# Two graph-attention layers on eight cores: ScalarE instead of VectorE copies the turned rows out of PSUM

**Profiler page.** How to read it: one execution, slowest core, us unless ns; L and a number is a source line. 1 busy time by engine, 2 the same in 40 slices (tenths; PEclk the granted TensorE clock), 3 DMA queues, 4 the chain that set the end, 5 groups by cost and what they waited for, 6 DMA issues and landing times.

```text
span 524.6 us, 10645 instructions; the slowest of 8 cores (522.0 to 524.6 us)
## 1 busy us (share of the span) xinstructions
PE 456.0 (87%) x4059; PEld 375.1 (71%) x4059; DVE 466.5 (89%) x1247; ACT 327.0 (62%) x609; POOL 81.1 (15%) x118
## 2 busy tenths in 40 slices
PE   8887999789996799799797979797997979986588
PEld 8554658668785678678585858686886858886465
DVE  2999799999999999989998999999999966898984
ACT  0243598669858686767665676867766632447390
POOL 0164101011120101001010101010100000448300
PEclk9999999979998999979897989999898979999799
DMA  7749003526663645535353645555463310820001
GB/s 189 235 61 126 2 1 51 82 26 81 93 82 65 83 88 77 96 42 78 77 82 66 86 86 76 96 74 99 51 89 61 50 40 22 218 64 2 1 0 34
DMA packets 31443, 38.48 MB, mean 73 GB/s; under 512 B 1920, under 2 KB 22304, under 8 KB 31392
## 3 DMA queue, kind: packets, MB, share of 16 engines
q0 software_dynamic: 9360, 22.16, 31.3%
q1 hardware_dynamic: 21264, 14.69, 10.3%
q10 hardware_dynamic: 768, 0.95, 0.7%
HBM read 56.11 MB, written 3.83 MB: 114 GB/s over the span
## 4 chain that ended last, share of the span: by engine, by line
DVE 63%; PE 20%; ACT 8%; issue 6%; DMA 2%; POOL 0%; DVEq 0%; SPq 0%; ACTq 0%; POOLq 0%
DVE work L776 21%; DVE work L661 12%; PE acc L1134 5%; PE acc L1122 5%; PE acc L1248 3%; PE acc L224 3%; ACT hrow L388 2%; DMA work<-in_w 2%; DVE work L890 2%; DVE work L912 2%; DVE mix L794 2%; ACT work L445 2%; DVE hparts L655 1%; DVE rstd L608 1%; DVE stats L618 1%
## 5 line engine op out<-in xcount | busy, mean ns | idle before, releaser
L1122 PE MATMUL acc<-yv,work 128*128 128x258 f16 x1352 | 180.9, 283 | 35.2 <-DVE mix L805 35.2
L1134 PE MATMUL acc<-yv,work 128*128 128x257 f16 x1352 | 177.7, 281 | 5.5 <-DVE work L661 5.4
L1122 PEld LDWEIGHTS acc<-yv,work 128*128 128x128 f16 x1352 | 134.4, 100 | 60.9 <-DVE mix L805 38.3
L1134 PEld LDWEIGHTS acc<-yv,work 128*128 128x128 f16 x1352 | 135.2, 100 | 28.4 <-DVE work L661 6.3
L776 DVE SCALAR_TENSOR_TENSOR work<-work,kgcol 128x256 f32<-128x256 f32 x338 | 147.9, 479 | 6.1 <-ACT work L437 6.1
L437 ACT ACTIVATE work<-work,bcol 128x256 f32<-128x256 f32 x338 | 141.1, 494 | 2.3 <-DVE work L661 2.0
L661 DVE TENSOR_TENSOR work<-work 128x1280 f16<-128x1280 f32 (+1 forms) x65 | 99.8, 1535 | 12.4 <-ACT work L445 12.4
L445 ACT ACTIVATE work<-work 128x1280 f16<-128x1280 f32 (+1 forms) x65 | 84.7, 1303 | 34.0 <-PE acc L1134 21.2
L315 POOL DMA_DIRECT2D work<-in_strips x65 | 34.9, 538 | 317.9 <-PE acc L1134 160.8
L224 PE MATMUL acc<-whi,ht 128*128 128x512 f16 (+3 forms) x224 | 40.8, 273 | 5.1 <-DVE ht L644 3.3
L387 ACT ACTIVATE hparts<-xin,shift,rstd 128x256 f16<-128x256 f32 x26 | 15.4, 592 | 41.9 <-DVE shift L611 41.9
(11 more groups left out here) (152 smaller groups left out, 543.4 us busy)
## 6 DMA issues: line engine op xcount, KB each, us to landing
work<-in_strips POOLq DMA_DIRECT2D x52, 320.0 KB, 5.1
work<-in_strips POOLq DMA_DIRECT2D x13, 384.0 KB, 5.4
xin<-in_x SPq DMA_DIRECT2D x13, 256.0 KB, 4.6
work<-h_rows SPq DMA_DIRECT2D x2, 1536.0 KB, 12.2
h_rows<-hparts SPq DMA_DIRECT2D x13, 128.0 KB, 2.6
work<-in_x SPq DMA_DIRECT2D x2, 768.0 KB, 14.5
work<-in_x SPq DMA_DIRECT2D x1, 1280.0 KB, 16.1
h_rows<-whi SPq DMA_DIRECT2D x7, 128.0 KB, 3.4
```

What stands on the lines that cost most here:

```text
L1122: nc.tensor.matmul(bank_a(i)[:, 0:D + 2], a_ring[:, k % AR, j - a, c], yv[:, j, (Y_HI, Y_LO)[q], :], start=(j == 0 and q == 0), stop=(j == ...
L1134: mm = nc.tensor.matmul(bank_w(i)[:, 0:D + 1], x_ring[:, k % XR, q, j - a, c], yv[:, j, (V_HI, V_CROSS)[q], 0:D + 1], start=(j == 0 and q ...
```

**Old kernel.**

- time, median of 3 runs: 528.06 us (527.59 to 531.14)
- profiled execution, its time: 526.44 us
- its span, slowest core: 524.6 us (all cores 522.0 to 524.6)
- PE busy: 456.0 us (87%)
- DVE (VectorE) busy: 466.5 us (89%), x1247
- ACT (ScalarE) busy: 327.0 us (62%), x609
- POOL (GpSimd) busy: 81.1 us (15%)
- chain that ended last: DVE 63%, PE 20%, ACT 8%, issue 6%

**Computes.**

```
# N = 3327 nodes, D = 256; adj is N x N of zeros and ones
h = relu(layernorm(x))
x = x + L0(h)      # gates from adj @ h; e = where(adj, exp(-leaky_relu(s_left + s_right)), 0)
                   # sigmoid(gate_a * (e / sum(e)) @ (h @ W_sa) + gate_b * (adj @ (h @ W_gcnb) + b))
h = relu(layernorm(x))
x = x + L1(h)      # k = h @ edge_w; e = where(adj, k @ k.T, -big)
                   # (adj * softmax(h @ node_w) * softmax(e)) @ (h @ weight) + bias
```

**Change tried.** The 26 calls of `turn_copy` move from VectorE's program to ScalarE's, to the same iteration of the chunk loop, but there ahead of the statistics' end that VectorE had before it: ScalarE's copies stand behind the exponentials of the chunk. The pair behind the last strip but one stays behind that strip's mix, and the last pair of the score stage moves from n = NORM_AT - 1 of VectorE's loop to n = TURN_AT of ScalarE's.

```diff
+            def turn_copy(n):
+                act.wait_ge(turn_mm, n + 1)
+                nc.scalar.activation(ht[:, :, n * P:(n + 1) * P], tr16[n % 2][:, 0:4 * P].rearrange("p (q i) -> p q i", q=2 * KC),
+                                     ACT.Copy).then_inc(turn_out, 1)
...
                 if 2 <= k - 7 < S_GROUPS:
                     spread(k - 7)
+                if k % CPS == 2 and s >= 1:
+                    for i in tiles:
+                        turn_copy(i - UT)
...
                 gate_tanh(UT * s + u)
                 mix_tanh(UT * s + u)
+            for u in range(UT):
+                turn_copy(UT * (s - 1) + u)
...
                         norm(T - UT + u)
+                if n == TURN_AT:
+                    for u in range(UT):
+                        turn_copy(T - UT + u)
...
-            def turn_copy(n):
-
-                vec.wait_ge(turn_mm, n + 1)
-                v.tensor_copy(ht[:, :, n * P:(n + 1) * P], tr16[n % 2][:, 0:4 * P].rearrange("p (q i) -> p q i", q=2 * KC)).then_inc(turn_out, 1)
...
-                if k % CPS == 2 and s >= 1:
-                    for i in tiles:
-                        turn_copy(i - UT)
...
-            for u in range(UT):
-                turn_copy(UT * (s - 1) + u)
...
-                if n == NORM_AT - 1:
-                    for u in range(UT):
-                        turn_copy(T - UT + u)
```

**Effect.** Run time went up by 0.62%.

The changed kernel takes 531.85 us (median of 14 runs, 530.52 to 533.5) against 528.61 us before (median of 14 runs): a ratio of 1.0062, with a 95% interval of 1.0049 to 1.0074. It is some 3.3 us slower. A ratio in this document is taken over executions in the faster of the chip's two states and is not simply the quotient of the medians; where the two differ, both are given. The forecast was 528.3 us, with a range that ended at 530.0.

The account below looks back on a forecast made before the run. VectorE was 89% busy and 63% of the chain that ended last, but the loop's copies were taken to be off that chain. Terms 0 + 1.0 - 0.75 gave 0.3 us, hence 528.3 us, range 526.6 to 530.0.

Parts of the forecast that it names:

- The loop: Chunk loop: 22 copies leaving VectorE gain 0, as it then waits longer for exponentials; ScalarE, idling 3.64 us, loses nothing.
- the failing step: Start of score stage: copies ahead of ScalarE's first score copy delay first mask, first maximum and last strip's normalising, about 1.0 us.
- the term of 1.0 us: Start of score stage: the loss counted for two copies going ahead of the first score copy, about 1.0 us.
- The last pair: Score stage: the last two copies leave a stretch where VectorE worked without a break, saving 0.75 us.
- The rival of the prediction: Chunk loop: ScalarE's copies not hidden, each of 11 strips about 1.1 us longer, 540 us; 4% for over 1% slower.
- The chance of 93%: Whole kernel: chance given to a time within 1%, beside 3% for over 1% faster and 4% for over 1% slower.
- the sum, +0.3 us: Whole kernel: loop 0, start of score stage plus 1.0, last pair minus 0.75, that is 0.3 us.

**Why the prediction was wrong, step by step.**

**The main cause.** Two of the 26 moved copies made the kernel slower: those that stand on ScalarE ahead of the first copy of scores out of PSUM, at the start of the score stage. With these two alone moved, and the other 24 left on VectorE, the ratio was 1.0062 (1.0040 to 1.0084), the same as for the whole change (1.0062); by the medians, 531.88 against 529.34 us, it was 2.5 us. With all 26 on ScalarE but this pair three score copies later, the ratio was 1.0016 (0.9994 to 1.0039).

**The loop.** The prediction said that the 22 copies of the loop save VectorE nothing, since the chain goes from the shift of a strip through ScalarE's normalising and exponentials, and cost ScalarE nothing, since it idles there. Rows of one strip on core 7 bear this out: VectorE's wait for the exponentials went from 0.56 to 1.23 us, and the stretch from shift to next bounding stayed at 2.79 us. With the loop's copies alone moved to ScalarE the ratio was 1.0005 (0.9979 to 1.0031). A loss of up to 1.6 us is not excluded by it, and one strip of the 13 grew in every trace with these copies on ScalarE, by 0.7 to 1.0 us in the mean of the cores.

**The start of the score stage: the failing step.** The prediction had two copies ahead of ScalarE's first score copy delay GpSimd's first mask, VectorE's first maximum and the last strip's normalising by 1.0 us, and priced nothing beyond that. The delay itself was there: the first score copy came 0.95 us later, and the first maximum 0.68 us. But the last shift came 1.52 us later, and the stage grew by 3.06 us, from 78.26 to 81.32. What the term of 1.0 us left out came in two parts:

- A clash of VectorE and GpSimd. GpSimd's two masks ran back to back, and the first maximum started just behind the start of the second. VectorE's copy was held by that mask and took 1.38 instead of 0.43 us. With only one of the two copies ahead, the maximum started 0.19 us later, before the second mask, lasted 0.43 us, and the last shift was 0.14 us later.
- What follows from it. TensorE waited 3.26 instead of 1.62 us for the folded maxima. On five of eight cores its granted clock then fell to the half level (1.2 GHz), and the maxima's way to ScalarE took up to 2.86 instead of 1.48 us. The first exponential was 3.5 us later on those cores and 1.9 us on the other three, so the clock makes about 1.0 us in the mean. With the two copies alone moved, TensorE waited 2.17 us and the clock fell on seven cores; in the kernel before and in the other four kernels measured, with a wait of 1.62 us, it stayed full there on all eight. No run took the clock's part away alone; that it belongs to this chain is read from the rows.

**The last pair.** The prediction counted 0.75 us saved for the copies of the last two tiles, since VectorE worked there without a break. Moving them alone gave 1.0009 (0.9992 to 1.0026), and VectorE's first maximum of the second half started at 22.33 us as before. An unbroken row of operations was taken for a limit. Part of their time was waiting for GpSimd inside the operations, and what VectorE saved went into that: the maximum behind the copies took 1.69 us, beside a mask of GpSimd, where it took 1.22 before, and it ended at the same time. This miss alone would have left the forecast at 529.1 us, inside its range.

**The rival of the prediction.** Its way to a slower time, 540 us by copies not hidden on ScalarE in each strip, did not happen. The kernel became slower mainly at one place, and not in each strip. The chance of 93% for a time within 1% fitted the outcome, and so did the sign of the sum, +0.3 us; but a 1% band is wide enough to hold a loss whose larger part was not foreseen, and that is no sign of a right account. The range, up to 530.0 us, did not hold it, as it had no price for what a 1 us delay meets next.

**On moving work off a busy engine.** The Trainium skill, "Perfetto Trace Analysis", section "Optimizing Scalar/DVE Operations", says that offloading to ScalarE may make sense where VectorE is saturated, and that an operation with a VectorE performance mode is faster there. The copy was faster on VectorE, 415 ns in the median against 578 on ScalarE; the trace does not show in which mode it ran. As for the offloading, VectorE's busy share fell from 89% to 87% and the kernel lost 0.6%.

**What to carry to other kernels.**

Before moving an operation to an idler engine, look at what stands behind it in that engine's program order, most of all at the first instruction of a new stage: ScalarE had time for all 26 copies, and two of them in front of the one score copy that the stage waited for cost about 3 us, while with the same two three copies later the stage grew by only 0.3 us. Price a delay by where it lands and not by its length: ask which GpSimd operation the delayed VectorE operation will now meet, and how long TensorE then stands still. And a back-to-back row of VectorE operations isn't yet a limit, if GpSimd works beside it: time in which an operation is held is shown as busy (1.38 us for a copy of 0.43), so compare the duration of one operation with its undisturbed twin first.

**What the runs showed of the hardware that wasn't expected.**

- A VectorE operation on 128x2 elements of float32 took 1.00 to 1.14 us instead of 0.16 when it started within a GpSimd mask of 128x512 float32. This came twice ahead of the last shift in the kernel before and twice with the change, where the 128x512 copy was held besides. Batch-norm statistics and copies out of PSUM that started within a mask kept their 0.41 to 0.42 us.
- One of the loop's 13 strips, the one from the third shift to the fourth, reacts to the change. At the product for the second layer's queries TensorE waited 3.07 us for a turned tile on core 3 before and doesn't wait after; instead it runs ahead and waits 4.13 us for the mix at the next strip, with a granted clock of 0.50 (the half level) from 195 to 199 us behind it. Timeline of TensorE, changed kernel, core 3:

```profile
179.35 2.27 PE L224 MATMUL turn<-ht 128*128 128x416 f16 x12
...
195.04 2.76 PE L1122 MATMUL acc<-yv,work 128*128 128x258 f16 x12 [4.13 <-DVE mix L813]
```

  That strip took 28.7 us on every core before and 28.7 to 30.7 us after. In the mean of the cores it took 28.73 us in each of the three traces with the loop's copies on VectorE, and 29.44 to 29.68 in the four with them on ScalarE, so the strip's part is a repeated effect. The timed runs with the loop's copies alone show no loss clear of their interval, so how much of it reaches the kernel's time stays open.
